# Graph stage and FFN in one program, with batch 0 entering the FFN early and GpSimd adding the masked rows

## The diff under test

`prepare` and `ffn_attention` become one program block. The order of each engine's work changes: after batch 0 the scale and the quantisation of its four tiles are settled, the FFN pipeline starts, and what is left of the graph stage (graph sums of batches 2 and 3, statistics and deviations of batches 1 to 3, rounding, transposing and copying of `w_down`) is put between the operations of FFN steps 0, 1 and 2 by `between`. The column sums of `w_down` move from step 1 to 2, their use from step 2 to 3. Buffers are laid out anew so that both stages fit side by side.

In the graph sum TensorE only transposes the four blocks; GpSimd adds the masked tile to X first, and VectorE waits for it before it adds the transposed sum.

```diff
-        prepare(nc, stack, mem, base, ps, m, x, ...)
-        ffn_attention(nc, stack, mem, base, ps, m)
+        graph_ffn_attention(nc, stack, mem, base, ps, m, x, ...)
...
 # TensorE
             def graph(b, few=range(TB)):
                 pe.wait_ge(ab, TB * (b + 1))
                 for t in few:
                     i = b * TB + t
                     if i >= 4:
-                        pe.wait_ge(xup, i - 3)
-                    pe.matmul(ps[:, i % 4, :], m["EYE"], SIM[:, i, :], start=True, stop=False, skip_group_check=True)
+                        pe.wait_ge(xup, i - 3 if i < 2 * TB else i - 1)
                     for u in range(TB):
-                        ins = pe.matmul(ps[:, i % 4, u * P:(u + 1) * P], SIM[:, b * TB + u, t * P:(t + 1) * P], m["EYE"],
-                                        start=False, stop=u == TB - 1, skip_group_check=True)
+                        ins = pe.transpose(sum_bank(i)[:, u * P:(u + 1) * P], SIM[:, b * TB + u, t * P:(t + 1) * P], m["EYE"])
                     ins.then_inc(atp, 1)
...
             graph(1)
-            total(2)
-            graph(2)
-            graph(3)
-            turned(2, range(8))
+            pe.wait_ge(late, 32)
...
             def tile_step(i, inner, sums, trans, quant, down):
...
+                if i == 0:
+                    total(2)
...
+                    if i < 2:
+                        graph(2 + i, (c,))
+                    if i == 1 and c >= 2:
+                        turned(2, ((0, 1, 2), (3, 4))[c - 2])
                 if i == 1:
+                    turned(2, (5, 6, 7))
+                if i == 2:
                     for q in range(IT):
                         ins = pe.matmul(Dn, ONESB, m["WDT"][:, q, :], start=q == 0, stop=q == IT - 1)
                     ins.then_inc(cs_ps, 1)
...
 # ScalarE
+            magnitudes(2, (0,))
             deviations(0)
-            magnitudes(2, (2, 3))
-            deviations(1)
-            act.wait_ge(ws_ok, 3)
-            ternary(2, (0, 1))
-            deviations(2)
-            ternary(2, (2, 3))
-            deviations(3)
-            evacuate(2, range(1, 8, 2))
+            magnitudes(2, (1, 2, 3))
+
+            def between(i, c):
+
+                if (i, c) == (0, 0):
+                    deviations(1)
+                    act.wait_ge(ws_ok, 3)
+                elif (i, c) == (0, 1):
+                    weight_rounded(2, (0, 1))
+                elif (i, c) == (0, 2):
+                    weight_rounded(2, (2, 3))
+                elif (i, c) == (0, 3):
+                    weight_signs((0, 1))
+                elif (i, c) == (1, 0):
+                    weight_signs((2, 3))
+                elif (i, c) == (1, 1):
+                    deviations(2)
+                elif i == 1:
+                    evacuate(2, (2 * c - 3,))
+                    if c == 3:
+                        evacuate(2, (5, 7))
+                elif (i, c) == (2, 1):
+                    deviations(3)
...
 # GpSimd
+            pool.drain()
+            for i in range(NT):
+                pool.wait_ge(ab, i + 1)
+                pool.tensor_tensor(m["X"][:, i, :], m["X"][:, i, :], SIM[:, i, :], ALU.add).then_inc(own_ok, 1)
             pool.memset(TOP, LOW + QB - 1)
...
+            for n, few in enumerate((slice(0, TB), slice(TB, NT))):
+                pool.wait_ge(gv_ok, n + 3)
+                pool.tensor_tensor(rstd[:, few], var[:, few], m["NHALF"][:, few], ALU.pow).then_inc(gr_ok, 1)
...
 # VectorE
-            def add(b):
-                for i in range(b * TB, (b + 1) * TB):
-                    v.wait_ge(atp, i + 1)
-                    v.tensor_tensor(m["X"][:, i, :], m["X"][:, i, :], ps[:, i % 4, :], ALU.add).then_inc(xup, 1)
-                # then bn_stats, bn_aggr and the negated mean of the batch
+            def add_rows(few):
+                for i in few:
+                    v.wait_ge(own_ok, i + 1)
+                    v.wait_ge(atp, i + 1)
+                    v.tensor_tensor(m["X"][:, i, :], m["X"][:, i, :], sum_bank(i), ALU.add).then_inc(xup, 1)
+
+            def between(i, c):
+
+                if i == 0:
+                    if c == 0:
+                        weight_scale(2)
+                    else:
+                        add_rows((2 * TB + c - 1,))
+                    if c == 2:
+                        deviation(1)
+                elif i == 1:
+                    add_rows((2 * TB + 3 + c,))
+                    if c == 0:
+                        row_stats(2)
+                    if c == 2:
+                        deviation(2)
+                        evacuate(2, (0,))
+                    if c == 3:
+                        evacuate(2, (2,))
+                        add_rows((NT - 1,))
+                        evacuate(2, (4, 6))
+                elif c == 0:
+                    row_stats(3)
+                elif c == 2:
+                    deviation(3)
+                elif c == 3:
+                    settle(1, slice(TB, NT))
...
             evacuate(1, range(4))
-            add(0)
+            add_rows(range(TB))
+            row_stats(0)
             evacuate(1, range(4, 8))
+            add_rows(range(TB, 2 * TB))
             deviation(0)
-            add(1)
-            weight_scale(2)
-            add(2)
-            deviation(1)
-            add(3)
-            deviation(2)
-            deviation(3)
-            # then the scales of all 16 tiles, and evacuate(2, range(0, 8, 2))
+            settle(0, slice(0, TB))
...
             scaled(0)
             v.drain()
             rounded()
-            v.drain()
+            row_stats(1)
+            v.wait_ge(late, 32)
             steps(tile_step)
```

More of the change, by code:

```diff
@@ L138, in round_e4m3, with after, column, tile @@
     return v.tensor_tensor(o, t, mg, ALU.subtract)
-def prepare(nc, stack, mem, base, ps, m, x, ctx_in, wq, wk, gamma, w_gate, w_up, w_down, w_out, eye, had):
+def after(i, n):
+    return not isinstance(i, int) or i >= n
+def column(t, i):
+    return t[:, i:i + 1] if isinstance(i, int) else t[:, bass.ds(i, 1)]
+def tile(t, i):
+    return t[:, i, :] if isinstance(i, int) else t[:, bass.ds(i, 1), :].rearrange("p a d -> p (a d)")
+NLD = 16 * 2 * len(PAIRS)
+def load_stacks(sp, m, d, b):
+    for j, (qp, kp) in enumerate(PAIRS):
+        rows = slice(HD * j, HD * (j + 1))
+        for src, dst, w in ((m["QD"][qp], m["QS"], 2 * G * HD), (m["KD"][kp], m["KS"], 2 * HD)):
+            sp.dma_start(dst[rows, d, :, :], src[w * d:w * (d + 1), bass.ds(b * S, S)]
+                         .rearrange("(h r) s -> r h s", r=HD)).then_inc(m["ld"][d], 16)
+def graph_ffn_attention(nc, stack, mem, base, ps, m, x, ctx_in, wq, wk, gamma, w_gate, w_up, w_down, w_out, eye, had):
     sem = lambda n: stack.enter_context(nc.semaphore(n))
@@ L155, in prepare @@
     bad = a.take([4])
-    BEST, PICK, IOTA = (a.take([NT, 9]) for _ in range(3))
+    BEST, CHOICE, IOTA = (a.take([NT, 9]) for _ in range(3))
     PART = a.take([3, 4])
@@ L792, in after @@
-def after(i, n):
-    return not isinstance(i, int) or i >= n
-def column(t, i):
-    return t[:, i:i + 1] if isinstance(i, int) else t[:, bass.ds(i, 1)]
-def tile(t, i):
-    return t[:, i, :] if isinstance(i, int) else t[:, bass.ds(i, 1), :].rearrange("p a d -> p (a d)")
-NLD = 16 * 2 * len(PAIRS)
-def load_stacks(sp, m, d, b):
-    for j, (qp, kp) in enumerate(PAIRS):
-        rows = slice(HD * j, HD * (j + 1))
-        for src, dst, w in ((m["QD"][qp], m["QS"], 2 * G * HD), (m["KD"][kp], m["KS"], 2 * HD)):
-            sp.dma_start(dst[rows, d, :, :], src[w * d:w * (d + 1), bass.ds(b * S, S)]
-                         .rearrange("(h r) s -> r h s", r=HD)).then_inc(m["ld"][d], 16)
@@ L912, in units, with radix_select @@
             step(u, u % KV, B, False, u - 1 < NG, u - 2 < NG, True)
+    def radix_select(v):
+        ib, ic, icb, iK, iF = (q.bitcast(I32) for q in (best, cand, cbits, keep, f0))
+        ibit = bit.bitcast(I32)
+        v.memset(ib, 0)
+        v.memset(ibit, -2 ** 31)
+        with v.Fori(0, 32):
+            v.drain()
+            v.tensor_scalar(ic, ib, ibit[:, 0:1], None, ALU.bitwise_or)
+            v.drain()
+            v.tensor_scalar(iF, ic, -1, 31, ALU.bitwise_xor, ALU.arith_shift_right)
+            v.drain()
+            v.tensor_scalar(iF, iF, -2 ** 31, None, ALU.bitwise_or)
+            v.drain()
+            v.tensor_tensor(icb, ic, iF, ALU.bitwise_xor)
+            v.drain()
+            for i in range(NT):
+                v.tensor_scalar(CMP[:, i, :], SIM[:, i, :], cbits[:, i:i + 1], 0.0, ALU.is_ge, ALU.add,
+                                accum_out=cnt[:, i:i + 1])
+                v.drain()
+            v.tensor_scalar(iK, cnt, TOPK - 0.5, -1.0, ALU.is_ge, ALU.mult)
+            v.drain()
+            v.tensor_scalar(iK, iK, ibit[:, 0:1], None, ALU.bitwise_and)
+            v.drain()
+            v.tensor_tensor(ib, ib, iK, ALU.bitwise_or)
+            v.tensor_scalar(ibit, ibit, 1, None, ALU.logical_shift_right)
+        v.drain()
```

(415 more changed lines are left out.)

646 lines of the change are left out of this document (117 added, 529 removed).

## The program it belongs to

```python
# layer 0, "graph": top-k masked similarity of the context, made symmetric
sim = (Q @ K^T summed over heads) / (sqrt(32) * 4)
A = sigmoid(sim) * (sim >= k-th largest of the row)
x = x + (1 - g) * layernorm(x) + g * (A + A^T) * 0.5
# layer 0, FFN: ternary weights, 8-bit activations, Hadamard transform
xn = layernorm(x)
h = silu(bitlinear(xn, w_gate)) * bitlinear(xn, w_up)
x = x + bitlinear(hadamard(h), w_down)
# layer 1: attention of 32 heads over the context, then an fp8 product
```

## The kernel as it stood

| | us |
|---|---|
| median of 3 runs (lowest, highest) | 972.92 (968.89, 973.84) |
| the profiled execution's own time | 974.49 |
| its span in the profile | 972.6 |
| TensorE busy | 794.0 |
| VectorE busy | 815.5 |
| ScalarE busy | 686.6 |
| GpSimd busy | 321.0 |

### Profiler output for the unedited kernel

The page is one execution under the profiler, slowest core; times in us unless marked ns, Lnnn a source line. Parts: engine busy times, 40 slices in busy tenths (PEclk is TensorE's granted clock), DMA queues, the critical chain, the costliest instruction groups (busy, mean ns, idle before and its releaser), DMA issues. The chain is left out here.

```text
span 972.6 us, 14023 instructions
## 1 busy us (share of the span) xinstructions
PE 794.0 (82%) x4695; PEld 384.5 (40%) x4731; DVE 815.5 (84%) x1249; ACT 686.6 (71%) x1153; POOL 321.0 (33%) x513
## 2 busy tenths in 40 slices
PE   7302176688999999998887999999999999988844
PEld 3102065345666666665632333332333233322222
DVE  5889987499999999998576888889888888899785
ACT  3879769436787887877736777777777667766765
POOL 6153301200334443443235333332333333333324
PEclk9756598699999999999897999999999999999969
DMA  9403140000010011011941222332332332000078
GB/s 315 171 0 123 51 174 1 1 0 1 1 34 19 16 34 33 1 33 34 128 68 34 42 43 43 43 42 43 43 43 43 43 42 43 2 2 2 2 209 137
DMA packets 49527, 51.90 MB, mean 53 GB/s; under 512 B 7600, under 2 KB 38320, under 8 KB 48944
## 3 DMA queue, kind: packets, MB, share of 16 engines
q1 hardware_dynamic: 44080, 46.42, 21.0%
q0 software_dynamic: 5376, 4.59, 3.1%
HBM read 34.34 MB, written 16.25 MB: 52 GB/s over the span
## 5 line engine op out<-in xcount | busy, mean ns | idle before, releaser
L1021 ACT ACTIVATE mem<-ps 128x512 f32<-128x512 f32 x512 | 281.1, 611 | 109.7 <-PE ps L1144 106.7
L1455 DVE TENSOR_REDUCE mem<-ps 128x2 f32<-128x1024 f32 x256 | 306.2, 1222 | 62.1 <-PE ps L1165 56.4
L1144 PE MATMUL ps<-mem 99*128 99x512 bf16 x512 | 179.4, 385 | 7.1 <-ACT mem L1021 4.7
L1165 PE MATMUL ps<-mem 96*128 96x512 bf16 x512 | 155.1, 384 | 15.2 <-DVE mem L1455 14.8
L1185 PE MATMUL ps<-mem 128*32 128x512 f32 x1024 | 136.2, 605 | 0.0
L1144 PEld LDWEIGHTS ps<-mem 99*128 99x128 bf16 x512 | 48.8, 97 | 168.4 <-ACT mem L1021 107.7
L1371 DVE TENSOR_TENSOR mem<-mem 128x1024 f32<-128x1024 f32 x64 | 78.5, 1226 | 0.0
L1370 DVE TENSOR_TENSOR mem<-mem 128x1024 f32<-128x1024 f32 x64 | 78.0, 1219 | 0.3
L1121 PE MATMUL ps<-mem 128*128 128x128 f32 x512 | 73.6, 288 | 3.3 <-ACT mem L974 3.2
L1112 PE MATMUL ps<-mem 128*128 128x512 bf16 x255 | 66.6, 383 | 4.4 <-DVE mem L1435 4.2
L1356 POOL TENSOR_TENSOR mem<-mem 128x256 f32<-128x256 f32 x32 | 25.1, 785 | 135.4 <-DVE mem L1494 135.4
(11 more groups left out here) (244 smaller groups left out, 1358.4 us busy)
## 6 DMA issues: line engine op xcount, KB each, us to landing
mem<-q_parts SPq DMA_DIRECT2D x96, 128.0 KB, 4.1
q_parts<-mem SPq DMA_DIRECT2D x24, 256.0 KB, 3.0
mem<-in_x SPq DMA_DIRECT2D x4, 1024.0 KB, 9.7
mem<-in_L_ffn_w_gate SPq DMA_DIRECT2D x4, 1024.0 KB, 14.4
mem<-in_L_ffn_w_up SPq DMA_DIRECT2D x4, 1024.0 KB, 6.6
mem<-in_L_ffn_w_down SPq DMA_DIRECT2D x4, 1024.0 KB, 6.7
out<-mem SPq DMA_DIRECT2D x16, 256.0 KB, 3.0
out<-mem POOLq DMA_DIRECT2D x16, 256.0 KB, 3.9
```

The source lines that it names most:

```text
L1021: act.activation(PT[:, g % 2 * TB + n // G, n % G, :], ST[:, BANKS[n], :], ACT.Exp, scale=HD ** -0.5).then_inc(e_ok, 1)
L1144: pe.matmul(ST[:, BANKS[n], :], KS[0:ROWS, d, k, t * P:(t + 1) * P], QS[0:ROWS, d, G * k + j, :], start=True, stop=True).then_inc(st_ps, 1)
L1165: ins = pe.matmul(SM[half(u, c)][:, h, :], QS[0:KROWS, d, G * k + 2 * (c % 2) + h, t * P:(t + 1) * P], KS[0:KROWS, d, k, :], start=True, s ...
L1455: v.tensor_reduce(MX[:, g % 2, 2 * (c % 2):2 * (c % 2) + 2, c // 2:c // 2 + 1], SM[half(u, c)], AX.X, ALU.max, negate=True).then_inc(mx_ok, 1)
```

## Expected

VectorE was taken to bound FFN steps 0 to 2: 58 us of its work from 145 plus 12 to 14 of waits end near 216, not 225; less 1 to 2 given back, about 7 us gained: 966.0 us, range 958 to 974.

## On the chip

Change in run time: +0.6%.

| | before | after |
|---|---|---|
| median of 8 runs (lowest, highest), us | 970.54 (968.89, 973.84) | 977.47 (975.40, 979.45) |
| span of the profiled execution, us | 972.6 | 973.6 |
| VectorE busy, us | 815.5 | 829.0 |
| GpSimd busy, us | 321.0 | 347.7 |
| TensorE busy, us | 794.0 | 772.0 |

The ratio is 1.006, with a 95% interval of 1.0039 to 1.008: slower by a little, where about 7 us of gain were forecast. The spans lie closer than the medians, as the profiled execution of the kernel before was a long one of its own (974.49 us) and that of the kernel after its shortest (975.40).

What follows compares the result with a forecast made beforehand.

Steps and rivals of the forecast that it cites:

- The FFN would start near 145 us: After batch 0 is scaled: maxima end near 142, scaling and quantising add some 3 us; tile 0 starts near 145, not 180.
- GpSimd's additions, 1209 ns each: Graph stage: 16 additions from about 117 end near 136, constants and power near 140; not the last wait.
- 35 us of early start: Start of the FFN: tile 0 near 145 instead of 180, mostly not saved, as work moves into FFN steps 0 to 2.
- 12 to 14 us of waits: FFN step 0, where ScalarE's moved 20 us stand between its Silus, and later steps: waits add some 12 to 14 us.
- 33.1 us of old work: FFN steps 0 to 2 before the change: VectorE's own work, 33.1 us in 44.6 us.
- an old end of 225: End of FFN steps 0 to 2 in the kernel before, 225 us; forecast to be near 216 after the change.
- The moved column sums: FFN step 3, called crowded: moving the column sums into it gives back 1 to 2 us.
- Dropping the identity product: Graph sum: leaving out the identity matmul helps only TensorE, which is not the limit here; no gain counted.
- The way to the other side: FFN steps 0 and 1: Abs and Sign force table loads between Silus, losing another 12 us; about 979 us; slower 0.14.

## Looking back

### Why the prediction was wrong

The forecast was 966 us, some 7 us faster; the changed kernel took 977.47 us and is 0.6% slower. The main cause is that GpSimd's 16 additions run beside VectorE's 16 masking operations and slow them from 10.69 to 24.87 us. Shown by taking the additions out: with the two programs merged but TensorE still adding the masked rows, the kernel took 964.19 us, against 977.47 with both parts of the change, and its FFN began 13.7 us earlier and was 13.2 us ahead from step 3 on. Shown from the other side, too: with the additions alone, put into the unmerged kernel, the masking took the same 24.87 us and the kernel 983.06 us, ratio 1.0104. In between lies the merged kernel with a one-tensor GpSimd operation in place of each addition: the masking took 15.62 us and the kernel 968.91 us. Against the merge alone the masking is 4.9 and 14.2 us longer, and the kernel 4.7 and 13.3 us.

A step of the FFN is the turn of one of the 16 tiles, counted from its first transposes on TensorE. Point by point:

- **The FFN would start near 145 us, as VectorE's maxima for batch 0 end near 142.** This is the step that failed. The maxima ended at 155.5 and the first scaling began at 156.92. The forecast carried the masking at its old 10.69 us and gave the additions beside it no price. With the merge alone the maxima ended at 141.8 and the scaling began at 143.21, so the chain behind the masking was laid out rightly; the term that was mis-sized is the masking, 10.69 for 24.87 us.
- **GpSimd's additions, 1209 ns each, end near 136 and are not the last wait.** They took 1683 ns each beside the masking and ended at 142.8. They were indeed not waited for: the power behind them was ready six us before its use. But the forecast priced them only as something to wait for, and not by what they do to an engine that works at the same time.
- **Most of the 35 us of early start go back, since 25 us of VectorE's work move into steps 0 to 2, with 12 to 14 us of waits.** Held. Between the starts of steps 0 and 3 VectorE is busy 53.7 us in the changed kernel and 29.3 in the kernel before, 24.4 more, and idle 13.5 us of the 67.2. Steps 0 to 2 took 67 to 68 us instead of 40, with and without the additions, and after them the merge alone was 9.9 us ahead of the kernel before (step 3 at 212.32 instead of 222.24), where the forecast had 9. That the two agree so well is in part luck: the forecast counted 33.1 us of old work instead of 29.3, and an old end of 225 instead of 222.24, as its windows ran past the start of step 3, and the two slips nearly cancel.
- **The moved column sums give back 1 to 2 us, and from there nothing else differs.** The giving back did not show: from step 3 to step 15 pass 212.9 us in the kernel before, 213.1 in the changed kernel and 213.0 with the merge alone.
- **Dropping the identity product helps only TensorE, which is not the limit.** Held. In the unmerged kernel with the additions VectorE no longer waited for TensorE in the third batch's sums, but it then waited 6.46 us for ScalarE ahead of the last maxima, instead of 3.67, and the FFN started no earlier for it.
- **The way to the other side was table loads of ScalarE.** It did not happen: steps 0 to 2 hold a single table load, 1.28 us at 159.52. The other side was reached by a way that was not named.

The kernel before had shown the effect, in rows that were not weighed. These are lines of its timeline, earlier in the graph stage:

```profile
104.19 8.19 POOL L501 TENSOR_SCALAR mem<-mem 128x512 f32<-128x512 f32 x8 [12.73 <-ACT mem L408]
...
106.53 0.67 DVE L713 SCALAR_TENSOR_TENSOR mem<-mem 128x512 f32<-128x512 bf16 x1
107.27 0.69 DVE L716 MAX8 mem<-mem 128x8 f32<-128x512 f32 x1
107.89 1.08 DVE L713 SCALAR_TENSOR_TENSOR mem<-mem 128x512 f32<-128x512 bf16 x1
109.04 0.70 DVE L716 MAX8 mem<-mem 128x8 f32<-128x512 f32 x1
```

While GpSimd runs, two of VectorE's operations with two inputs in SBUF take longer, 1.08 us in these lines and 1.18 at 111.73, instead of 0.67; the MAX8 with one input stays at 0.69 to 0.70. Where VectorE's operation stays at 0.67, as at 106.53, GpSimd's operation beside it took 1.29 us instead of 0.76. A MAX8 stands there between two such operations of VectorE. In the change the masks follow one another, and 14 of the 16 have an addition beside them.

The Trainium skill, page "SBUF — State Buffer", section "Who interferes with whom", states that a VectorE instruction with two SBUF inputs contends with a GpSimd instruction that reads SBUF, while one with at most one SBUF input, outside VectorE's two-port modes, does not. The runs agree: a masking operation with two inputs went from 0.67 to 1.68 us beside the additions, and when the additions were held back until the masks were made, and so ran beside the statistics with one input, these took their 2.47 us for four as before. In that run two scalar operations on four elements, which read one tensor, were slowed all the same, from 0.17 to 1.12 and 1.31 us; whether they ran in a two-port mode no run here shows. The Trainium skill, same page, section "SBUF: two separate sides", states that whichever of the two starts first has the shared ports for its whole instruction while the other blocks. Fully in series, a mask and an addition would take 0.67 + 1.23 = 1.90 us, and a pair took 1.68.

What stays open is how far behind the changed kernel is. In the traces it is 3.4 us behind at step 15, but 1.0 at the end: between 452 and 474 us, where the FFN ends and attention begins, the kernel before loses 2.3 us against it. There TensorE's granted clock was 0.63 from 460 to 465 us and 0.50, its lower level, from 465 to 470, against 0.76 and 0.90 in the changed kernel at about the same work (463 to 473 us). The medians differ by 6.9 us. The kernel before had a median of 970.54 us in those runs and 973.84 in the runs of the experiments; against the latter the changed kernel would be 3.6 us behind. Whether that stretch makes the spread of the kernel before no run shows.

### What to carry to other kernels

Work that is given to GpSimd is not free because GpSimd is idle: look which VectorE operations will run beside it, and whether they read two tensors from SBUF; if they lead the stage, price them at the slowed rate (here 1.68 us instead of 0.67 for 512 elements). When a change has two parts, sum each by itself: here the merge alone won 0.9%, and the additions took it back and more. Moving work off the stretch where it collides can be enough: with the additions held back until the masks were made, the changed kernel was 0.5% faster than the kernel before (969.94 us, ratio 0.9954).

### What the runs showed of the hardware

- VectorE's masking operations on 128x512 f32 with two SBUF inputs started every 0.67 us alone, every 1.02 beside GpSimd operations with one tensor operand, and every 1.68 beside additions of two tensors. GpSimd's additions went from 1.23 us apart to 1.68.
- Where the two engines met only now and then, one of them paid: VectorE's operation took 1.08 or 1.18 us instead of 0.67, or GpSimd's 1.29 instead of 0.76.
- Scalar operations of VectorE on only four elements, 0.17 us alone, took 1.12 and 1.31 us beside the running additions, near the length of one addition (1.27): here even the smallest operations waited out a GpSimd instruction.
